# A DLRM tower on one core: two fields move from one-hot selection to row gathers for half of the batch, and the first ids are spread by TensorE

**Profiler page.** One profiled execution on the slowest core, in us unless ns is written; L12 is line 12 of the kernel. 1 busy time (PEld: TensorE's weight loads), 2 busy tenths in 40 slices (PEclk: granted clock), 3 DMA queues, 4 the chain that ended last, 5 costly groups with the idle time before them and its releaser, 6 DMA issues.

```text
span 412.9 us, 15182 instructions
## 1 busy us (share of the span) xinstructions
PE 376.8 (91%) x6576; PEld 214.6 (52%) x6576; DVE 229.6 (56%) x717; ACT 165.5 (40%) x264; POOL 275.8 (67%) x744
## 2 busy tenths in 40 slices
PE   0678788899999999999999999999999999998897
PEld 0344343456655555555555555555455554564586
DVE  2899999975567884026188885017168882000000
ACT  4345756631116954221444444221354425231222
POOL 6888889865547898665587998665588898610000
DMA  5954752211013786101277822110177211124710
GB/s 164 364 165 144 249 177 52 47 43 19 17 21 56 159 208 210 21 17 18 33 153 148 243 49 45 23 21 16 19 135 159 60 23 21 19 39 73 151 50 0
DMA packets 38267, 37.51 MB, mean 91 GB/s; under 512 B 13805, under 2 KB 26937, under 8 KB 38073
## 3 DMA queue, kind: packets, MB, share of 16 engines
q1 hardware_dynamic: 29576, 28.54, 27.2%
q0 software_dynamic: 6144, 6.30, 7.9%
q10 hardware_dynamic: 2480, 1.71, 1.5%
HBM read 28.45 MB, written 8.09 MB: 88 GB/s over the span
## 4 chain that ended last, share of the span: by engine, by line
PE 75%; DVE 16%; ACT 3%; DMA 3%; issue 2%; ACTq 1%; DVEq 0%
PE sel_ps L529 37%; PE tower_ps L575 13%; DVE onehot L474 12%; PE gram_ps L560 10%; PE tower_ps L585 6%; PE gat_ps L545 3%; PE tower_ps L529 3%; PE gat_ps L529 3%; DVE tabs L462 2%; ACT vecs L334 2%; DVE work L457 2%; DMA ids_wide<-ids_scratch 1%; DMA ids_scratch<-sel_f 1%; ACTq L180 1%; DMA sel_ids<-in_ids_sel_dram 1%
## 5 line engine op out<-in xcount | busy, mean ns | idle before, releaser
L474 DVE TENSOR_SCALAR onehot<-ids_wide,row_ids 128x512 bf16<-128x512 f16 x688 | 201.0, 364 | 94.0 <-PE sel_ps L529 81.3
L297 POOL DMA_INDIRECT rows<-in_tbl_dram,gat_ids x192 | 196.0, 1021 | 67.7 <-PE gram_ps L560 48.3
L529 PE MATMUL sel_ps<-onehot,tabs 128*64 128x512 bf16 x1872 | 212.4, 383 | 28.7 <-DVE onehot L474 16.5
L529 PEld LDWEIGHTS sel_ps<-onehot,tabs 128*64 128x64 bf16 x1872 | 111.1, 111 | 124.1 <-issue 28.3
L334 ACT COPY vecs<-sel_ps 64x256 f32<-64x256 f32 x144 | 87.4, 607 | 86.8 <-PE sel_ps L529 70.7
L293 POOL MEMSET spare<- 128x1 f32 x544 | 79.6, 146 | 20.3
L575 PE MATMUL tower_ps<-work,w_sb 128*128 128x512 f32 (+1 forms) x160 | 59.4, 516 | 1.4 <-ACT h L357 1.0
L560 PEld LDWEIGHTS gram_ps<-vecs 64*32 64x32 f32 x4096 | 38.5, 105 | 23.0 <-issue 21.1
L560 PE MATMUL gram_ps<-vecs 64*32 64x32 f32 x4096 | 42.8, 201 | 2.6 <-issue 1.6
L575 PEld LDWEIGHTS tower_ps<-work,w_sb 128*128 128x128 f32 x160 | 28.9, 190 | 20.7 <-issue 16.3
L481 DVE COPY work<-gram_ps 128x512 f32<-128x512 f32 x8 | 5.2, 686 | 52.6 <-PE gram_ps L560 52.6
(11 more groups left out here) (19 smaller groups left out, 56.5 us busy)
## 6 DMA issues: line engine op xcount, KB each, us to landing
ids_wide<-ids_scratch SPq DMA_DIRECT2D x40, 256.0 KB, 6.6
rows<-in_tbl_dram,gat_ids POOLq DMA_INDIRECT x192, 2.5
products<-work SPq DMA_DIRECT2D x12, 248.0 KB
products<-work SPq DMA_DIRECT2D x24, 120.0 KB
work<-in_packed_dram SPq DMA_DIRECT2D x5, 512.0 KB, 5.9
work<-products SPq DMA_DIRECT2D x9, 256.0 KB, 4.5
work<-in_packed_dram SPq DMA_DIRECT2D x3, 640.0 KB, 4.6
work<-in_packed_dram ACTq DMA_DIRECT2D x2, 512.0 KB, 4.7
```

Of the source, the lines that this page charges most:

```text
L297: nc.gpsimd.indirect_dma_start(out=rows[:, r, k, h, :], out_offset=None, in_=tables[GATHERED[k]], in_offset=bass.IndirectOffsetOnAxis(ap=g ...
L474: last = nc.vector.tensor_scalar(onehot[:, n % RING, c - c0, :], ids_wide[:, k, :], row_ids[chunks[k]][:, c:c + 1], None, ALU.is_equal)
L529: last[at] = nc.tensor.matmul(sel_bank(u, g)[DIM * at:DIM * at + DIM, :], tabs[:, first_chunk[k] + c, part, :], onehot[:, piece_no(u, g, h ...
```

**Old kernel.**

- time, median of 3 runs: 413.88 us (413.68 to 413.88)
- time of the profiled execution: 414.71 us
- its span: 412.9 us
- PE busy: 376.8 us (91%)
- DVE busy: 229.6 us (56%)
- ACT busy: 165.5 us (40%)
- POOL busy: 275.8 us (67%)
- chain that ended last, share of the span: PE 75%, DVE 16%, ACT 3%, DMA 3%
- granted TensorE clock: 1.0 throughout

**Computes.**

```python
e = jnp.stack([tbl_0[ids[:, 0]], tbl_1[ids[:, 1]], ..., tbl_31[ids[:, 31]]], axis=1)   # 2048 x 32 x 64
gram = jnp.einsum('bnd,bmd->bnm', e, e)
rows, cols = jnp.triu_indices(32, k=1)
z = gram[:, rows, cols]                                        # 496 products
h = jnp.concatenate([z, dense_ctx], axis=1)                    # 512
h = jnp.maximum(h @ W_top1 + b_top1, 0.0)                      # 512
h = jnp.maximum(h @ W_top2 + b_top2, 0.0)                      # 256
y = h @ W_top3
```

**Patch.** Fields 30 and 31 (1250 rows each), the last selected pair, are gathered in units 2 and 3: these units have nine selected pairs, four turns in each round, and 56 gathers in place of 48. A gather is followed by two spacers in unit 0 and by one in the others (before: three, or one for gathers 48 to 63), and POOL now waits for each spacer itself, not for the one ahead of it. BEHIND is renumbered, and the turns of units 2 and 3 start two pairs earlier.

In unit 0 the ids of the first four selected fields come in a small load of their own, are cast by DVE, and are spread over the partitions by four matmuls with a matrix of ones rows; ACT and DVE copy them out of PSUM. The loads of the other ids follow in ACT's queue, their cast stands behind the first four one-hots, and the order of DVE's work in pairs 0 to 2 of unit 0 is changed.

```diff
 N_PAIRS, N_TURNS = N_SEL // 2, len(GROUPS)
+MORE = (2, 3)
+GAT_FIELDS = GATHERED + SELECTED[-2:]
+N_ROWS = len(GAT_FIELDS)
...
 WIDE = 2
+N_FIRST = 4
...
-NEAR_SPACERS, SPACERS = 1, 3
-NEAR_SPACED = range(48, 64)
-BEHIND = {48: (0, 0, 0), 51: (0, 0, 1), 53: (0, 0, 2), 55: (0, 0, 3),
-          57: (0, 1, 0), 60: (0, 1, 1), 62: (0, 1, 2), 64: (0, 1, 3),
-          87: (1, 0, 0), 89: (1, 0, 1), 91: (1, 0, 2), 93: (1, 0, 3),
-          99: (1, 1, 0), 100: (1, 1, 1), 102: (1, 1, 2), 103: (1, 1, 3),
-          137: (2, 0, 0), 139: (2, 0, 1), 141: (2, 0, 2), 143: (2, 0, 3),
-          149: (2, 1, 0), 150: (2, 1, 1), 152: (2, 1, 2), 153: (2, 1, 3),
-          187: (3, 0, 0), 189: (3, 0, 1), 191: (3, 0, 2)}
+FIRST_SPACERS, SPACERS = 2, 1
+BEHIND = {50: (0, 0, 0), 53: (0, 0, 1), 55: (0, 0, 2), 57: (0, 0, 3),
+          59: (0, 1, 0), 62: (0, 1, 1), 64: (0, 1, 2), 66: (0, 1, 3),
+          92: (1, 0, 0), 95: (1, 0, 1), 98: (1, 0, 2), 101: (1, 0, 3),
+          107: (1, 1, 0), 108: (1, 1, 1), 110: (1, 1, 2), 111: (1, 1, 3),
+          147: (2, 0, 0), 150: (2, 0, 1), 153: (2, 0, 2), 156: (2, 0, 3),
+          162: (2, 1, 0), 163: (2, 1, 1), 165: (2, 1, 2), 166: (2, 1, 3),
+          202: (3, 0, 0), 205: (3, 0, 1)}
+def pairs(u):
+    return N_PAIRS - 1 if u in MORE else N_PAIRS
+def groups(u):
+    return GROUPS + [range(N_GAT, N_ROWS)] if u in MORE else GROUPS
+def turns(u):
+    return len(groups(u))
...
 def sel_no(u, g):
-    return N_PAIRS * u + g
+    return sum(pairs(v) for v in range(u)) + g
...
 def gat_no(u, r, x):
-    return N_TURNS * (ROUNDS * u + r) + x
+    return ROUNDS * sum(turns(v) for v in range(u)) + turns(u) * r + x
...
         row_ids = {c: sb(f"row_ids{c}", [P, c], F32) for c in sorted(set(chunks))}
-        gat_ids = sb("gat_ids", [P, UNITS * ROUNDS * 2 * N_GAT], I32)
+        gat_ids = sb("gat_ids", [P, UNITS * ROUNDS * 2 * N_ROWS], I32)
...
         onehot = sb("onehot", [P, RING, half_most, UNIT], BF16)
-        rows = sb("rows", [P, ROUNDS, N_GAT, 2, DIM], F32)
+        rows = sb("rows", [P, ROUNDS, N_ROWS, 2, DIM], F32)
...
         h1 = sb("h1", [P, J1, UNIT], F32)
+        first_ids = h1[0:N_FIRST, 0, :].bitcast(I32)
+        first_f16 = sb("first_f16", [N_FIRST, UNIT], F16)
+        spreader = sb("spreader", [N_FIRST, N_FIRST, P], F16)
...
         y_out = [sem(f"y_out{b}") for b in range(2)]
+        def first_bank(k):
+            return tower_ps[:, k, :] if k < 2 else gat_ps[:, k - 2, :]
...
-            first = ROUNDS * 2 * N_GAT
+            first = ROUNDS * 2 * N_ROWS
...
             sp.wait_ge(scratch_out, 16)
-            load_wide(0, 0)
             load_stage(2)
-            load_wide(0, 1)
+            load_wide(0, 2)
...
             sp.dma_start(gat_ids[:, first:], ids_gat[:, first:]).then_inc(gat_ids_in[1], 16)
-            for w in range(2, N_SEL // WIDE):
+            for w in range(3, N_SEL // WIDE):
...
             for u in range(LAST):
-                for w in range(N_PAIRS):
+                for w in range(pairs(u + 1)):
...
             def spacer():
-                n = next(count)
-                if n > 0:
-                    pool.wait_ge(spaced, n)
                 nc.gpsimd.memset(spare[:], 0.0).then_inc(spaced, 1)
+                pool.wait_ge(spaced, next(count) + 1)
...
             def gather(u, r, x, k, h):
-                at = ((u * ROUNDS + r) * 2 + h) * N_GAT + k
+                at = ((u * ROUNDS + r) * 2 + h) * N_ROWS + k
                 nc.gpsimd.indirect_dma_start(
-                    out=rows[:, r, k, h, :], out_offset=None, in_=tables[GATHERED[k]],
+                    out=rows[:, r, k, h, :], out_offset=None, in_=tables[GAT_FIELDS[k]],
...
                     pool.wait_ge(gat_ids_in[u], 16)
-                of_unit = [(r, x, k, h) for r in range(ROUNDS) for x in range(N_TURNS) for k in GROUPS[x] for h in range(2)]
+                of_unit = [(r, x, k, h) for r in range(ROUNDS) for x in range(turns(u)) for k in groups(u)[x]
+                           for h in range(2)]
+                first = sum(len(x) for v in range(u) for x in groups(v)) * ROUNDS * 2
                 for n, (r, x, k, h) in enumerate(of_unit):
-                    if u > 0 and k == GROUPS[x].start and h == 0:
+                    if u > 0 and x < turns(u - 1) and k == groups(u)[x].start and h == 0:
                         pool.wait_ge(gat_full, gat_no(u - 1, r, x) + 1)
-                    if len(of_unit) * u + n in BEHIND:
-                        chunk_done(*BEHIND[len(of_unit) * u + n])
+                    if first + n in BEHIND:
+                        chunk_done(*BEHIND[first + n])
                     gather(u, r, x, k, h)
-                    for _ in range(NEAR_SPACERS if len(of_unit) * u + n in NEAR_SPACED else SPACERS):
+                    for _ in range(FIRST_SPACERS if u == 0 else SPACERS):
...
                 act.wait_ge(gat_full, n + 1)
-                at, fields = GROUPS[x].start, len(GROUPS[x])
+                at, fields = (GROUPS[x].start if x < N_TURNS else FIELDS - 2), len(groups(u)[x])
...
-            act.dma_start(sel_ids[:], ids_sel).then_inc(sel_ids_in, 16)
+            def first_wide(k):
+                act.wait_ge(first_spread, k + 1)
+                nc.scalar.copy(ids_wide[:, k, :], first_bank(k)).then_inc(first_wide_act, 1)
+            act.dma_start(first_ids, ids_first).then_inc(first_ids_in, 16)
...
                    .then_inc(stage_in[g], 16)
+                if g == 0:
+                    act.dma_start(sel_ids[:], ids_sel).then_inc(sel_ids_in, 16)
+            first_wide(0)
             high(0)
+            first_wide(2)
+            first_wide(3)
...
             for u in range(UNITS):
-                for g in range(2, N_PAIRS):
+                for g in range(2, pairs(u)):
...
                         middle(g + 4)
-                    if g >= N_PAIRS - N_TURNS:
-                        gathered(u, 0, g - N_PAIRS + N_TURNS)
+                    if g >= pairs(u) - turns(u):
+                        gathered(u, 0, g - pairs(u) + turns(u))
...
         def _(dve):
-            dve.wait_ge(sel_ids_in, 16)
-            nc.vector.tensor_copy(sel_f16[:], sel_ids[:]).then_inc(sel_f16_ready, 1)
+            dve.wait_ge(ident_ready, 1)
+            nc.vector.tensor_copy(spreader[:], ident[0:N_FIRST, 0:N_FIRST].unsqueeze(2).broadcast_to([N_FIRST, N_FIRST, P]))\
+              .then_inc(spreader_ready, 1)
+            dve.wait_ge(first_ids_in, 16)
+            nc.vector.tensor_copy(first_f16[:], first_ids).then_inc(first_ready, 1)
+            dve.wait_ge(first_spread, 2)
+            nc.vector.tensor_copy(ids_wide[:, 1, :], first_bank(1)).then_inc(first_wide_dve, 1)
...
-            def one_hots(u, g, half):
-                if half == 0:
-                    dve.wait_ge(wide_in[g], 16 * (u + 1))
-                for at in range(2):
+            def one_hots(u, g, half, fields=(0, 1)):
+                for at in fields:
+                    if half == 0 and u == 0 and g < N_FIRST // 2:
+                        if (g, at) == (0, 1):
+                            dve.wait_ge(first_wide_dve, 1)
+                        else:
+                            dve.wait_ge(first_wide_act, max(1, 2 * g + at))
+                    elif half == 0 and at == 0:
+                        dve.wait_ge(wide_in[g], 16 * (u if g < N_FIRST // 2 else u + 1))
...
+            one_hots(0, 0, 0, (0,))
+            dve.wait_ge(sel_ids_in, 16)
+            nc.vector.tensor_copy(sel_f16[:], sel_ids[:]).then_inc(sel_f16_ready, 1)
             rest(0)
+            one_hots(0, 0, 0, (1,))
             low(0)
-            one_hots(0, 0, 0)
+            one_hots(0, 0, 1)
             rest(1)
-            one_hots(0, 0, 1)
+            one_hots(0, 1, 0)
...
             rest(2)
-            for g in range(1, N_PAIRS):
+            one_hots(0, 1, 1)
+            low(2)
+            rest(3)
+            for g in range(2, N_PAIRS):
...
             for u in range(1, UNITS):
-                for g in range(N_PAIRS):
+                for g in range(pairs(u)):
...
                     pe.wait_ge(gat_emptied, n - 1)
-                pe.wait_ge(rows_in[r][x], 16 * 2 * len(GROUPS[x]) * (u + 1))
-                for at, k in enumerate(GROUPS[x]):
+                pe.wait_ge(rows_in[r][x], 16 * 2 * len(groups(u)[x]) * sum(x < turns(v) for v in range(u + 1)))
+                for at, k in enumerate(groups(u)[x]):
...
                 if c == 0:
-                    pe.wait_ge(sel_emptied, N_PAIRS * (u + 1))
-                    pe.wait_ge(gat_emptied, gat_no(u, r, N_TURNS - 1) + 1)
+                    pe.wait_ge(sel_emptied, sel_no(u + 1, 0))
+                    pe.wait_ge(gat_emptied, gat_no(u, r, turns(u) - 1) + 1)
...
+            pe.wait_ge(spreader_ready, 1)
+            pe.wait_ge(first_ready, 1)
+            for k in range(N_FIRST):
+                nc.tensor.matmul(first_bank(k), spreader[:, k, :], first_f16[:], start=True, stop=True)\
+                  .then_inc(first_spread, 1)
...
```

(37 more changed lines are left out.)

**Forecast.** The prediction took DVE to bound the kernel up to 73 us and PE after. Its sum was 413.9 - 12.0 (moved pair) - 4.0 (start) + 1.0 (later loads) + 0.4 (ACT copy) = 399.3 us; predicted 399.2, range 396.5 to 403.0.

**Effect.** Faster: a run takes 2.8% less time than it did.

The changed kernel takes 402.0 us (median of 8, 400.6 to 402.8) against 413.7 us (median of 8, 412.9 to 413.9): ratio 0.9716, 95% interval 0.9698 to 0.9735. The profiled execution took 402.34 us with a span of 400.5 us, against 414.71 and 412.9 us before; the difference of the spans, 12.4 us, is what the traces can account for.

What follows compares the result with a forecast made beforehand.

Steps and rivals of the forecast that it cites:

- a pair at 6.59 us of PE: Selections of units 2 and 3: the pair taken out is 60 matmuls, 6.59 us of the chain in each unit.
- 0.6 us for the added transposes: Units 2 and 3: two turns of two transposes each replace the pair, about 0.6 us, leaving 6.0 us gain a unit.
- the step that carried the forecast: After 73 us the chain runs almost wholly through PE, so removing a pair gains 12.0 us in units 2 and 3.
- upper bound of 403.0: Upper end of the range 396.5 to 403.0 us given around the predicted 399.2 us.
- forecast 3.0 us: Start of unit 0: 4.0 us gained from DVE's waits, about 1 us given back by later tables and ids.
- two idle waits of 2.9 and 1.7 us: DVE at the start: 1.7 us idle for the ids' round trip, 2.9 us before its first table part.
- gain 1.7 + 2.3 us: DVE at the start: round-trip wait gone, eight one-hots of 2.49 us fit in and around the second wait; 4.0 us.
- The 1 us set aside for later transfers: Start: tables and other ids are issued some 3 us later, which may give back about 1 us.
- 1.3 us for a gather: POOL, 56 gathers a unit: estimated with one spacer, 73 us against about 85 us a unit, so rows come in time.
- The 0.4 us for one more ACT copy before unit 3's gram: Before unit 3's gram: one more copy by ACT stands in the way, costing about 0.4 us.
- The way in which the time could have risen: Units 1 to 3: closer gathers slow DVE's one-hots to 0.37 us, gathers late; about 416 us, slower given 0.02.

**Why the prediction was right, and which terms were off.**

**The cause of the gain.** The kernel is faster because fields 30 and 31 are no longer selected in units 2 and 3. With the moved pair alone the kernel took 403.37 us against 413.42, with the new start alone 413.39 against 413.42 (both with the new spacers). In the traces the selections of the two units are 6.6 and 6.7 us shorter. The forecast set a pair at 6.59 us of PE, less 0.6 us for the added transposes, so 12.0 us in both; it was 13.3. Two of the four added transposes fall in the gram stages and are counted there, and waits of PE for one-hots, 0.49 us in unit 2 and 0.74 in unit 3 before, shrank to 0.2 us and to nothing; the forecast had read PE's selections as without a gap. That PE set the pace of these units, and that nothing else would at once take its place, was the step that carried the forecast, and it held.

**How near the sum came.** It gave 399.3 us, and the time is 402.0. By the traces the start brought 2.1 us less than forecast and the grams cost 1.9 us that were not in it; 1.3 us more from the pair and the 0.4 us below went the other way. Without these two it would have been 403.7 us, above the upper bound of 403.0, so that it lies inside the range is in part luck.

**The start: forecast 3.0 us, measured 0.9 us in the trace, and not resolved in the times.** The forecast had read DVE's two idle waits of 2.9 and 1.7 us and filled them with the first one-hots. That came true: DVE had finished its first eight one-hots and the first table parts at 9.85 us, some 4 us sooner for the same work. What the forecast left out was the engine that uses the one-hots. PE's first 24 selections took 5.3 us, 634 ns each against 381 ns later, and with a ring of four pieces DVE had to stand 2.12 us for them. Then PE stood from 25.1 to 28.0 us for ACT's copies, the granted clock fell to 0.50, and the next 24 took 4.14 us in place of 2.7. With PE kept busy in both stretches by products that nothing reads, the wait vanished and pair 8, the first selection from which the chain runs through PE alone, began at 69.9 us and not at 72.6 (73.5 in the kernel before, so 3.6 us gained); so PE's speed, and not the tables or transfers, held unit 0. The step that failed is "gain 1.7 + 2.3 us": a wait that ends sooner is worth only what the next wait behind it allows. The 1 us set aside for later transfers was not what was lost.

The first stretch is one where the granted clock reads 1.00 while the matmuls run at half speed; the durations are the evidence. The Trainium skill, TensorE: Matmul & The Clock Gate, section "What's actually happening", says that an idle PE is in the 1.2 GHz state and that activity lifts it. By durations the traces agree, 5.3 and 2.8 us for the same 24 matmuls; by the clock column they agree only at 30 us, where it reads 0.50.

**The grams: not in the forecast, 1.9 us lost in the stages that hold them.** I had asked of POOL only whether the rows come in time, with 1.3 us for a gather. They did: its gathers start 1.33 to 1.45 us apart, and no turn waits for rows. But POOL now works through the grams of units 2 and 3 where it had waited before, and a chunk of 128 matmuls beside it takes 1.6 to 1.8 us against 1.3. The four chunks of unit 2's first round take 6.5 us against 5.7, all of the 0.8 us lost there; in unit 1 they account for 0.4 of 0.6 us, and in unit 3 for more than the 0.5 us, part of which other waits took up. With gathers held back, and nothing else changed, all four chunks looked at went to 1.3 or 1.4 us, and one that got gathers went from 1.3 to 1.8. The time did not fall, 402.63 us, since the held rows then came late in unit 3. Why PE pauses beside a gather isn't known; no run separates POOL's instruction from its transfers.

**Terms that were small.** The 0.4 us for one more ACT copy before unit 3's gram didn't appear: 2.9 us from the last selection to the first gram matmul, and 3.1 before. The way in which the time could have risen, one-hots slowed by closer gathers to 0.37 us each, didn't come: eight of them on the chain take 2.24 us as before.

**What stays open.** Whether the 2.7 us that a fast PE wins in unit 0 could reach the end. The kernel that kept PE busy took 403.85 us against 401.97 for the changed kernel beside it, because PE then stopped for 0.8 to 0.9 and 1.4 to 2.3 us in unit 1 at the same two instructions in both profiles, with no engine or transfer of the kernel to wait for. They are 1277 matmuls and weight loads apart. The Trainium skill, Runtime: NRT & Kernel Launch, section "Instruction fetch mechanics", says that an engine refills its instructions in blocks of 256 over a transfer queue of its own, and that this is mostly hidden; five blocks are 1280. The traces agree: PE went on 1.2 to 1.4 us after a packet of the instruction queue had landed, other stops of one execution are 512 and 768 instructions apart, and of the queue's 51 packets in the changed kernel two have such a stop of 0.3 us or more behind them. Why the filled stream met two long ones, no run shows.

**What to carry to other kernels.**

When a producer is brought forward, look at once at the consumer that empties its ring: a PE that has stood idle can work at half speed (here at the start and after 2.9 us, not after 1.8), and the first work after an idle stretch can take back the gain. Price work moved off the bounding engine by that engine's rows, since this term held within about a tenth. When work is added to an engine that was waiting, ask what its waits had kept apart: here they had kept gathers out of the grams. Filler that keeps PE busy is itself 128 instructions here, and its kernel measures those too.

**What the runs showed of the hardware that was not expected.**

- PE's first 24 selection matmuls took 4.4 to 5.4 us in the profiles of the kernels with the new start, and 2.8 us later, at a granted clock that reads 1.00 both times; after 2.9 idle us the clock column did fall, to 0.50 by 30 us.
- A gram chunk of 128 small matmuls takes 1.30 us alone, 1.4 with one gather of POOL in it, and up to 1.8 us with gathers all through it, though all transfers together move only 21 to 35 GB/s then. The time goes in pauses of 0.1 to 0.3 us that end about 0.2 or 0.6 us after a gather's start.
